# Batches 1 to 3 of the normalised tokens turned by way of DRAM and VectorE instead of TensorE

## The edit

The normalised tokens of batches 1 to 3 are stored to DRAM and loaded back so that each quarter of 32 features stands on its own 32 partitions; VectorE's transposition of 32x32 blocks then gives `xn_t`. `mixed` is the scratch for it. The transfers stand in SyncE's list after the shared experts' weights, between the queries of batch 0, and ahead of the zeros. The side tasks `turn` fall away, shared tasks may start from t=15, the gates move to t>=25, the ranking to t>=45; the start of the routed experts (139) stays.

```diff
-RANKED_FROM = 43
+GATES_FROM = 25
+OTHERS_AT = {GATES_FROM - 4 + 3 * (b - 1) + h: (b, h) for b in range(1, BATCHES) for h in range(HALVES)}
+RANKED_FROM = 45
...
     for b in range(1, BATCHES):
-        first += [("turn", b, 0), ("turn", b, 1), ("gate", b)]
+        fixed += [(GATES_FROM + 3 * (b - 1), ("gate", b))]
+    fixed = sorted(fixed)
...
-        elif done <= RATES[phase] * (t - from_t):
+        elif t >= 15 and done <= RATES[phase] * (t - from_t):
...
+        xn_dram = dram("xn_dram", (BATCHES * TOKENS, EMBED))
...
+        split = mixed[:, :, :].rearrange("p (b j) e -> p b (j e)", b=BATCHES)
...
-            for a in range(1, 4):
+            def move_first(a):
                 for r in range(4):
                     place_queries(sp, 0, a, r).then_inc(q_in[0], 16)
+
+            move_first(1)
...
+            for b in range(1, BATCHES):
+                sp.wait_ge(normed, (b + 1) * TILES)
+                sp.dma_start(xn_dram.rearrange("(b j p) e -> b p j e", b=BATCHES, p=P)[b], xs[:, b * TILES:(b + 1) * TILES, :]).then_inc(xn_out[b - 1], 16)
+            move_first(2)
+            for b in range(1, BATCHES):
+                sp.wait_ge(xn_out[b - 1], 16)
+                for q in range(4):
+                    sp.dma_start(split[32 * q:32 * q + 32, b, :].rearrange("p (j f) -> p j f", f=32),
+                                 xn_dram.rearrange("(b j i) (q f) -> b q i j f", b=BATCHES, i=32, q=4)[b, q]).then_inc(xn_in[b - 1], 16)
+            move_first(3)
             sp.wait_ge(consts, 1)
...
-                if kind == "turn":
-                    _, b, h = task
-                    dve.wait_ge(side_written, use + 1)
-                    nc.vector.tensor_copy(xn_t[:, b * TOKENS + h * BANK:b * TOKENS + (h + 1) * BANK], side).then_inc(side_read, 1)
-                elif kind == "gate":
+                if kind == "gate":
...
+            def turn_others(b, h):
+
+                dve.wait_ge(xn_in[b - 1], 4 * 16)
+                nc.vector.transpose(xn_t[:, b * TOKENS + h * BANK:b * TOKENS + (h + 1) * BANK], split[:, b, h * BANK:(h + 1) * BANK]).then_inc(xt_turned, 1)
...
+                    if t in OTHERS_AT:
+                        turn_others(*OTHERS_AT[t])
...
-                if kind == "turn":
-                    _, b, h = task
-                    for j in range(4):
-                        last = turn_tile(b, 4 * h + j, SIDE_BANK, j * P)
-                    last.then_inc(side_written, 1)
-                elif kind == "gate":
+                if kind == "gate":
+                    pe.wait_ge(xt_turned, 2 * task[1])
                     gates(task[1])
```

More of the change, by code:

```diff
@@ L252, in program @@
         p_step, v_step = sem("p_step"), sem("v_step")
+        xn_out, xt_turned = [sem(f"xn_out{b}") for b in range(1, BATCHES)], sem("xt_turned")
+        xn_in = [sem(f"xn_in{b}") for b in range(1, BATCHES)]
         ident_ready, consts = sem("ident_ready"), sem("consts")
```

## What the kernel has to compute

```
xn = layernorm(x)                               # x: 4 batches x 1024 tokens x 128, f32
q  = (xn @ Wq.T + bq) * 8 ** -0.5               # 16 heads of 8
kv = xn @ Wkv.T + bkv                           # one key and one value of 8 for all heads
attn = softmax(q.reshape(16 * 1024, 8) @ k.T) @ v   # per batch
scores = softmax(xn @ gate_w.T); top 2 of 8 experts, capacity 1280 each
y  = sum over the two experts of w * down(silu(gate(xn)) * up(xn))
sh = shared experts on xn, two of 128
out = x + attn @ Wo.T + bo + y + sh
```

## Where the time went without the edit

| what | value |
|---|---|
| median of 3 runs | 573.49 us (572.68 to 574.08) |
| the profiled execution, its own time | 572.72 us |
| span in the profile | 571.0 us, mean granted TensorE clock 0.972 |
| TensorE matmuls busy | 519.8 us (91%) |
| ScalarE busy | 506.4 us (89%) |
| VectorE busy | 263.1 us (46%) |
| GpSimd busy | 155.3 us (27%) |
| from 143 to 286 us | TensorE 137.90 and ScalarE 138.12 of 143 us |
| from 57 to 71 us | TensorE 10.66 and ScalarE 10.32 of 14 us |

### Its profile

How to read it: one execution, slowest core, us unless ns; L and a number is a source line. 1 busy time by engine, 2 the same in 40 slices (tenths; PEclk the granted TensorE clock), 3 DMA queues, 4 the chain that set the end, 5 groups by cost and what they waited for, 6 DMA issues and landing times. The chain is left out here.

```text
span 571.0 us, 14568 instructions
## 1 busy us (share of the span) xinstructions
PE 519.8 (91%) x5900; PEld 188.4 (33%) x5900; DVE 263.1 (46%) x688; ACT 506.4 (89%) x592; POOL 155.3 (27%) x174
## 2 busy tenths in 40 slices
PE   3599788989999999999999999998999999999993
PEld 1234222323333333323333333322333333333331
DVE  4973766353233333445344443445444345454342
ACT  2587776988999999998999999997999999999992
POOL 2200134777775000003000000003000067777050
PEclk9799988999999999999999999998999999999997
DMA  5289223517323422221461414131320022233020
GB/s 153 66 234 298 66 67 24 68 48 183 74 55 70 59 54 55 47 54 30 110 118 29 79 30 80 29 56 46 96 66 21 22 60 80 76 80 80 11 60 18
DMA packets 97958, 42.10 MB, mean 74 GB/s; under 512 B 57056, under 2 KB 93664, under 8 KB 97888
## 3 DMA queue, kind: packets, MB, share of 16 engines
q1 hardware_dynamic: 92976, 32.53, 25.9%
q0 software_dynamic: 4096, 8.40, 5.9%
q10 hardware_dynamic: 816, 0.21, 0.2%
HBM read 15.88 MB, written 16.84 MB: 57 GB/s over the span
## 5 line engine op out<-in xcount | busy, mean ns | idle before, releaser
L519 ACT ACTIVATE probs<-ps 128x1024 f32<-128x1024 f32 x512 | 485.0, 1038 | 27.3 <-PE ps L971 25.4
L986 PE MATMUL ps<-probs,v_sb 128*32 128x512 f32 x2048 | 275.1, 610 | 7.6 <-DVE o_turned L693 6.5
L971 PE MATMUL ps<-queries,keys 32*128 32x512 f32 x1024 | 131.4, 502 | 15.9 <-ACT probs L519 4.2
L971 PEld LDWEIGHTS ps<-queries,keys 32*128 32x128 f32 x1024 | 49.6, 184 | 200.9 <-ACT probs L519 170.3
L487 POOL DMA_INDIRECT xs<-results_dram,info x64 | 61.3, 958 | 96.6 <-DMA results_dram<-results 61.6
L705 DVE SCALAR_TENSOR_TENSOR gated<-tanh_sb,ps 128x256 f32<-128x256 f32 x72 | 30.3, 421 | 121.2 <-ACT tanh_sb L528 120.6
L986 PEld LDWEIGHTS ps<-probs,v_sb 128*32 128x32 f32 x2048 | 49.4, 110 | 61.7 <-issue 34.0
L474 POOL DMA_INDIRECT slots_dram<-xs,slot_idx x64 | 63.3, 989 | 21.1 <-issue 19.2
L460 POOL TENSOR_TENSOR q_sq<-q_rows 128x1024 bf16<-128x1024 f32 x4 | 8.1, 2026 | 221.2 <-DVE q_rows L761 207.4
L993 PE MATMUL ps<-turned,routed_w 128*32 128x256 f32 x640 | 42.4, 382 | 0.7 <-DVE turned L733 0.7
L787 DVE COPY results<-ps 128x256 f32<-128x256 f32 x40 | 17.0, 424 | 47.0 <-PE ps L993 47.0
(11 more groups left out here) (135 smaller groups left out, 302.7 us busy)
## 6 DMA issues: line engine op xcount, KB each, us to landing
slots_dram<-zeros SPq DMA_DIRECT2D x1, 5120.0 KB, 19.0
results_dram<-results SPq DMA_DIRECT2D x40, 128.0 KB, 1.8
xs<-slots_dram SPq DMA_DIRECT2D x28, 160.0 KB, 4.3
queries<-q_high SPq DMA_DIRECT2D x30, 128.0 KB, 2.6
queries<-q_low SPq DMA_DIRECT2D x30, 128.0 KB, 2.6
base<-x SPq DMA_DIRECT2D x64, 32.0 KB, 1.9
out<-out_sb SPq DMA_DIRECT2D x32, 64.0 KB
xs<-x SPq DMA_DIRECT2D x3, 512.0 KB, 5.4
```

What stands on the lines that cost most here:

```text
L519: nc.scalar.activation(probs[:, to:to + 2, :], ps[:, s:s + 2, :], ACT.Exp, bias=-SHIFT).then_inc(exp_done, 1)
L971: last = nc.tensor.matmul(ps[:, (4 * u + g) % SCORE_BANKS, :], keys[rows, b % 2, c * P:(c + 1) * P], queries[rows, pair % 8, half * BANK:( ...
L986: last = nc.tensor.matmul(ps[32 * g:32 * g + 32, O_BANK, :], v_sb[:, b * TILES + c, :], probs[:, (4 * q + g) % RING, :], start=c == 0, sto ...
```

## A guess before measuring

The prediction took the late supply of the first routed tokens, behind SyncE's delayed zeros, to set the time: 573.5 + 9 us, a little less for side work already done, giving 581.5 us, range 570 to 588.

## On the chip

The kernel now needs 2.9% more time.

The changed kernel takes 588.76 us (median of 4 runs, 587.6 to 592.31) beside 573.09 us for the kernel before (569.52 to 574.08): a ratio of 1.0288 with a 95% interval of 1.0253 to 1.0322, 15.7 us slower. The profiled execution of the changed kernel (592.31 us, span 590.6 us, mean granted clock 0.949) is the slowest of its four, so its differences from the trace before (572.72 us) are up to 4 us larger than those of the medians.

What follows compares the result with a forecast made beforehand.

Steps and rivals of the forecast that it cites:

- The mechanism: SyncE's list: zeros, expert weights and `base` land about 14 us later, making the first routed task 9 us late.
- The slack: Chain to the first routed tokens: 2 us to spare at the scatter's start and 3 us at the tokens.
- these cost 10.5 us, and the rest of the stores and the wait for them about 4 us: SyncE's list ahead of the zeros: 1.5 MB of loads in 128-byte pieces, plus remaining stores, delay zeros about 14 us.
- its sum: Whole kernel: 573.5 + 9 us, a little less for side work already done, giving 581.5 us.
- The gain: TensorE, 36 to 60 us: removed transpositions give about 4 us, shared tasks ahead of the routing 1 us; 5 us.
- the last of these: First sum of shared outputs: waiting for batch 0's bias may stop the main engines earlier, within the same delay.
- give nothing back: After the first routed task: both main engines are nearly full, so the 9 us delay there stays.
- swallowed: At the first routed task: the wait absorbs the 5 us gained ahead of it.

## Afterwards

### Why the prediction was right in direction and short in size

**Main cause of the outcome.** The three stores and twelve loads were put ahead of the zeros in SyncE's list, and everything the routed experts need stands behind the zeros. They left 21.2 us later (57.52 instead of 36.32 us), the last bias ended 20.1 us later, and the first routed tokens were turned 15.45 us later; the kernel became 15.7 us slower by the medians (19.6 us between the two traced executions). The transfers alone, added to the kernel before with nobody waiting for the loaded data, made it 21.7 us slower with TensorE idle for 21 us at the first routed task. The changed kernel without the transfers, where VectorE turned the tokens as they lie (the same instructions on values in another order), took 569.59 us, 3.3 us less than before.

**The mechanism: right.** The prediction followed zeros, `base`, bias, scatter and first tokens, and said that VectorE and TensorE would stop at the first routed task. The trace shows VectorE waiting 7.03 us and TensorE 6.97 us there.

**The slack: right.** The prediction took 2 us of slack at the scatter's start and 3 us at the tokens. The traces give 20.1 - 18.4 = 1.7 us at the scatter, and 18.4 - 15.45 = 2.9 us between the scatter's start and the tokens.

**The step that failed: "these cost 10.5 us, and the rest of the stores and the wait for them about 4 us", 14 us in all (the first figure is that of the loads).** SyncE's timeline gives 11.54 us for the loads, so that term held. The other was 8.9 us, not 4: some 8 us in which SyncE issued nothing, because each of the three stores waited for its batch to be normalised, and 1.1 us for issuing the stores. Before, queries and weights filled that very stretch; now eight transfers of queries stood behind the wait, and SyncE issued them in 6.0 us between the last store and the zeros, ahead of and behind the loads. They are no loss beyond the 8.9 us: they moved out of the stretch in which SyncE now waits. The prediction counted from the end of the normalisation as if the list had been worked off up to there. With 20.1 us instead of 14 and the same slack its sum would have been 573.5 + 20.1 - 5 = 588.6 us, against 588.76 us measured; the range ended at 588. That the two agree so closely is partly luck: the traced execution was 15.45 us late at the first routed tokens but 19.44 us at the next attention output, and the lower clock behind the wait (about 2.7 us of that) stands in no term of the sum.

The Trainium skill, "DMA: Bandwidth & Descriptors", section "Anatomy of one DMA — SWDGE (gpsimd) path", says that "any semaphore wait happens on the issuing sequencer before dispatch". The trace agrees for SyncE's queue: the waits for normalised tokens show as 8.3 us in three pieces without an issue, and queries that did not need these tokens came after them. The Trainium skill, "DMA: Bandwidth & Descriptors", section "Specifications", puts the smallest transfer for the full rate at 512 bytes. The trace agrees in kind: 1.5 MB of loads in pieces of 128 bytes were issued in 11.54 us, 136 GB/s, and the zeros, stores in pieces of 512 bytes, flowed at 348 GB/s.

**The gain: smaller than said, and not seen in the changed kernel.** The prediction gave 5 us for the removed transpositions and the better order. With the transfers left out of the changed kernel the gain was 3.3 us by the medians. In the changed kernel the main line was 9 us behind instead of 5 us ahead at the routed experts. It had waited for the last queries of batch 0 (2.08 us), then ran at the lower clock (0.55 granted from 58 to 77 us), ScalarE stood 8.22 us behind the late gates, and VectorE waited 8.69 us for the first bias. The prediction named only the last of these. That loss did not set the time: with the transfers alone the main line was 2.8 us ahead at that point, waited 21 us instead of 7, and the kernel was no faster. That it is a second limit was seen when the last bias was moved behind the scatters: VectorE then waited only 0.52 us for the tokens, the main line was itself 12.4 us late ahead of the routed experts, and the kernel still took 586.9 us.

**That both main engines "give nothing back" afterwards: right for the delay, not for the gain.** How far the main line is behind the kernel before can be read at each of its 32 attention outputs; the routed experts begin between outputs 8 and 9. With the transfers alone the lag was 20.24 us at output 9 and 20.34 us at output 32. With the changed side tasks and no transfers the main line was 0.66 us ahead at output 9 and 5.61 us at output 32, so most of the gain came behind the point where the prediction had it swallowed. The changed kernel went from 19.44 us behind at output 9 to 17.19 us at output 22 and back to 19.39 us at output 32.

**Still open.** The transfers alone took 594.53 us and the transfers with the changed side tasks 588.76 us; the intervals of their ratios overlap, so it is open whether the changed side tasks give more there than the 3.3 us that they give without the transfers. Which side task gives it, and why the changed kernel's lag grew again behind output 22, was not followed up. No kernel had the transfers behind the zeros: that their place in the list costs the time, and not their traffic by itself, rests on SyncE's timeline.

### What to carry to other kernels

A DMA put into an engine's in-order list costs its place as well as its bytes: add the time that the engine takes to issue it (here 11.54 us for the loads) and the time that its semaphore wait holds the entries behind it (here some 8 us for the stores), and follow the entry behind it to the consumer that has the least slack. To price such a change, read the issuing engine's own timeline; DMA busy shares hide which entry is held. A kernel with the added transfers alone, read by nobody, shows the cost apart from the gain.

### What the runs showed of the hardware that was not expected

Behind the 5 MB of zeros the next small DMA took 13.92 us to issue before the change and 14.74 us after, while most of its siblings took 0.43 us. So this large DMA did not only keep the queue busy, it held the engine that issues to it, and the list behind it moved as a block.

TensorE's granted clock fell after short waits. In the changed kernel it waited 2.08 us for queries and, at 72.94 us, 3.60 us for ScalarE; the granted clock from 58 to 77 us was 0.55, and the group of 16 gate matmuls took 3.60 us instead of 1.96. After the 7 us wait at the routed experts the clock was low again for some 6 us (0.54 granted from 200 to 207 us). In the windows view (stretch, its length, then busy us and instructions of each engine, granted clock, DMA share, GB/s) of the changed kernel:

```profile
58.00:77.00 19.00, 13.32 (x69) 5.87 (x68) 8.47 (x23) 6.72 (x8) 0.00 (x0) 0.55 1.07 313
...
192.00:206.00 14.00, 7.03 (x48) 1.93 (x52) 2.02 (x5) 5.05 (x7) 6.17 (x5) 0.65 0.76 95
```

The Trainium skill, "TensorE: Matmul & The Clock Gate", section "Part 1: The HAM clock gate (the "warmup" mystery)", gives two speeds, 1.2 and 2.4 GHz. The trace agrees: the same eight matmuls that weigh the values take 1.06 us in one state and 1.94 us in the other. The lower one after the wait adds some 2.7 us: five groups from 200.39 us took 1.93, 0.80, 1.94, 0.80 and 1.49 us, and 1.07, 0.51, 1.07, 0.51 and 1.06 us at the full clock.
